# A relation layer on one core: coefficients and source rows prepared two steps ahead

**Profiler page.** How to read it: one execution, slowest core, us unless ns; L and a number is a source line. 1 busy time by engine, 2 the same in 40 slices (tenths; PEclk the granted TensorE clock), 3 DMA queues, 4 the chain that set the end, 5 groups by cost and what they waited for, 6 DMA issues and landing times.

```text
span 4203.1 us, 50478 instructions
## 1 busy us (share of the span) xinstructions
PE 3498.7 (83%) x16654; PEld 2388.5 (57%) x16745; DVE 2404.1 (57%) x4669; ACT 1139.8 (27%) x2797; POOL 2330.4 (55%) x2636
## 2 busy tenths in 40 slices
PE   3999999989999999999577777777767787887675
PEld 3899998955443454444255554555555554555454
DVE  7999999967776611012345454555454545455453
ACT  5999999930000001000111111111111111111110
POOL 5888888820266844420355555555555555555552
PEclk7999999999999999999777778777687777778776
DMA  6677777788899999998311111112111111112111
GB/s 184 194 206 205 207 208 208 203 269 276 245 268 260 288 277 284 299 302 293 94 47 48 49 51 48 53 51 55 50 53 48 53 50 53 47 52 57 48 52 30
DMA packets 496216, 605.91 MB, mean 144 GB/s; under 512 B 48096, under 2 KB 422276, under 8 KB 495860
## 3 DMA queue, kind: packets, MB, share of 16 engines
q1 hardware_dynamic: 442351, 511.25, 40.8%
q0 software_dynamic: 53600, 91.37, 8.4%
HBM read 434.03 MB, written 168.42 MB: 143 GB/s over the span
## 4 chain that ended last, share of the span: by engine, by line
PE 49%; ACT 16%; DVE 11%; issue 10%; another core or an unknown queue 6%; DMA 4%; DVEq 3%; POOL 1%; SPq 0%; POOLq 0%; ACTq 0%
PE PS L1177 21%; ACT arena L806 10%; PE PS L1243 8%; PE PS L1266 6%; ACT arena L822 5%; PE PS L1283 4%; DMA arena<-adjacency 4%; PE PS L1298 3%; DVE XT L1729 3%; PE PS L1222 2%; DVEq L1713 2%; PE PS L1064 1%; DVE H L1709 1%; PE PS L1275 1%
## 5 line engine op out<-in xcount | busy, mean ns | idle before, releaser
L758 POOL DMA_INDIRECT arena<-x_table,rec x1222 | 1161.8, 951 | 953.4 <-PE PS L1266 565.8
L1064 PE MATMUL PS<-arena 128*98 128x128 f32 x6272 | 761.3, 279 | 46.4 <-DVE arena L1459 13.0
L1064 PEld LDWEIGHTS PS<-arena 128*98 128x98 f32 x6272 | 708.2, 166 | 96.0 <-issue 50.6
L694 POOL TENSOR_SCALAR arena<-iota,H,arena 128x98 f32<-128x98 f32 x980 | 673.9, 701 | 91.6 <-PE PS L1064 88.9
L737 POOL DMA_INDIRECT sorted_records<-arena x346 | 419.1, 1211 | 524.2 <-PE PS L1177 459.6
L806 ACT ACTIVATE arena<-arena 128x98 f32<-128x98 f32 x1568 | 582.9, 686 | 12.7 <-DVE arena L1457 12.6
L1729 DVE TENSOR_TENSOR XT<-XT,PS 128x64 f32 x1222 | 269.0, 220 | 539.5 <-PE PS L1266 292.2
L1177 PE MATMUL PS<-arena,X 128*128 128x512 f32 (+1 forms) x1274 | 535.5, 574 | 33.3 <-DMA arena<-adjacency 32.7
L1283 PE MATMUL PS<-arena 128*128 128x336 f32 x728 | 314.8, 564 | 288.1 <-DVE XT L1729 171.4
L1177 PE MATMUL PS<-arena,H 128*128 128x512 f32 (+1 forms) x1274 | 523.7, 569 | 5.3 <-DMA arena<-adjacency 4.8
L822 ACT ACTIVATE arena<-PS 98x1024 f32<-98x1024 f32 x392 | 519.7, 1326 | 12.2 <-PE PS L1064 11.2
(11 more groups left out here) (259 smaller groups left out, 3152.5 us busy)
## 6 DMA issues: line engine op xcount, KB each, us to landing
arena<-adjacency SPq DMA_DIRECT2D x294, 768.0 KB
adjacency<-arena SPq DMA_DIRECT2D x196, 784.0 KB
arena<-adjacency SPq DMA_DIRECT2D x98, 832.0 KB
arena<-x_table,rec POOLq DMA_INDIRECT x1222
arena<-in_edge_type SPq DMA_DIRECT2D x279, 48.0 KB
arena<-in_edge_type SPq DMA_DIRECT2D x93, 64.0 KB
sorted_records<-arena POOLq DMA_INDIRECT x346
H<-x_table SPq DMA_DIRECT2D x12, 256.0 KB
```

Of the source, the lines that this page charges most:

```text
L694: last = nc.gpsimd.tensor_scalar(S1[:, r, :], iota[:, 0:M1], K1T[:, v:v + 1], WWT[:, v:v + 1], ALU.is_equal, ALU.mult)
L758: pool.indirect_dma_start(G[:, n % HELD_UNITS * UNIT_TILES + i, :], None, x1_d, bass.IndirectOffsetOnAxis(ap=SRC[:, t:t + 1], axis=0)).the ...
L1064: last = nc.tensor.matmul(bank(2 * q + j // 4, P, j % 4 * P)[0:M1, :], S1[:, r, :], S2[:, r, :], start=True, stop=True)
```

**Starting point.**

| what | us |
|---|---|
| median of three runs | 4166.0 |
| profiled execution | 4204.87 |
| its span | 4203.1 |
| PE busy in the span | 3498.7 (83%) |
| DVE busy | 2404.1 (57%) |
| POOL busy | 2330.4 (55%) |
| ACT busy | 1139.8 (27%) |

**Computes.**

```
hsrc = h[src]                      # gather a row of 128 per edge
coef = w_comp[etype]               # 32 relations x 8 bases
for b in range(8):
    msg = msg + hsrc @ weight[b] * coef[:, b][:, None]
msg = msg * norm                   # one number per edge
node_repr = segment_sum(msg, dst)  # add up by destination
out = layernorm(x + relu(node_repr + bias))
```

**Patch.**

- The coefficients of step s+2 are multiplied at the end of PE's step s; ACT copies them from PSUM bank 7 to SBUF (`coefficients_copied`, two buffers), and DVE's matrices read them there.
- The relation numbers of the sorted edges are stored to DRAM once, and each step SP loads them spread over 4 x 32 partitions (4 loads of 8 KB); one DVE comparison makes the zero-one matrix directly. PE's `relations` and ACT's `relations_copied` go.
- The source numbers of the sorted edges are stored to DRAM once, and each step SP loads a row spread over 128 partitions (128 KB). PE's `source_rows` and ACT's `rows_copied` go.
- PE's `sources` runs two steps ahead and in three parts (9, 6 and 6 matmuls).
- The ring's order becomes t0, w0 to w3, t1, turn of the next step. With four banks, t1 now waits until DVE has read out w0 of the same step; t0 waits for w2 of the step before; w1 for t1 of the step before; w3 for t0.
- PE's order in a step: t0, part 0 of sources(s+2), w0, w1, part 1, a block if one is full, w2, w3, t1, part 2, coefficients(s+2), turn of s+1.
- DVE's order: adds of t0, matrix(s+1), register loads, adds of w0 and w1, wide_matrix(s+1), adds of w2, w3 and t1, sources(s+3), loads for the next t0, relations(s+3). A finished chunk is summed and normalized at other places of the list, and written one step later.

The diff, cut to its core:

```diff
+SOURCE_PARTS = [(0, 3), (3, 5), (5, CLASS_BLOCKS)]
...
-    parts = [("tile", 0), ("tile", 1)]
+    if step == 0:
+        UNITS.append((0, "turn", 0))
+    UNITS.append((step, "tile", 0))
     if step < GROUPS:
-        parts = [("tile", 0), ("turn", 0), ("tile", 1)] + [("wide", i) for i in range(PER)]
-    UNITS += [(step, kind, i) for kind, i in parts]
+        UNITS += [(step, "wide", i) for i in range(PER)]
+    UNITS.append((step, "tile", 1))
+    if step + 1 < GROUPS:
+        UNITS.append((step + 1, "turn", 0))
...
+                        if n == 8 * NBLK - 6:
+                            sp.wait_ge(s_rown, 1)
+                            sp.dma_start(srow_d, SRCN).then_inc(s_rowd, 16)
+                            sp.dma_start(srel_d, RELN).then_inc(s_rowd, 16)
...
                 if s == 0:
-                    sp.wait_ge(s_sortcp, 3)
+                    sp.wait_ge(s_sortcp, 2)
+                    sp.wait_ge(s_rowd, 32)
+                    sp.wait_ge(s_hT, 2 * len(CHUNKS))
+                    sp.wait_ge(s_low, KEPT_CHUNK)
                 if s >= 2:
-                    sp.wait_ge(s_rel, 2 * (s - 1))
+                    sp.wait_ge(s_rel, marked_to(s - 2))
+                if s < GROUPS:
+                    first = group_of(s) * PER * P
+                    for c in range(PER):
+                        sp.dma_start(ETB2[s % 2][c * RELS:(c + 1) * RELS, :], bass.AP(srel_d.tensor, first + c * P, [[0, RELS], [1, P]])).then_inc(s_etb2[s % 2], 16)
...
+            def source_rows_spread(i):
+
+                if i >= 2:
+                    sp.wait_ge(s_st2, i - 1)
+                sp.dma_start(SROW[i % 2], bass.AP(srow_d.tensor, group_of(i) * PER * P, [[0, P], [1, PER * P]])).then_inc(s_srow[i % 2], 16)
...
+                if s < GROUPS:
+                    source_rows_spread(s)
                 types_spread(s)
...
+            def coefficients_copied(s):
+                act.wait_ge(s_coef, s + 1)
+                if s >= 2:
+                    act.wait_ge(s_c, 2 * (s - 1))
+                    act.wait_ge(s_c2, groups_to(s - 2))
+                n = (STEP_TILES + (PER if s < GROUPS else 0)) * BASES
+                nc.scalar.activation(COEF[s % 2][:, 0:n], bank(7, n), ACT.Copy).then_inc(s_coefc, 1)
...
-                if s + 2 < GROUPS:
-                    rows_copied(s + 2)
-                if s < GROUPS:
-                    turned_copied(s)
                 for n in events_in(s - 1):
                     block_taken(n)
                 for m in range(len(OUT_ORDER)):
                     if OUT_AT[m] == s - 1:
                         rooted(m)
+                if s + 2 < GROUPS:
+                    sources_copied(s + 2)
+                if s + 2 < STEPS:
+                    coefficients_copied(s + 2)
                 if s + 1 < GROUPS:
-                    sources_copied(s + 1)
-                if s + 2 < GROUPS:
-                    relations_copied(s + 2)
+                    turned_copied(s + 1)
...
+            def sources(i, part):
+                if part == 0:
+                    pe.wait_ge(s_st2, i + 1)
+                    if i:
+                        pe.wait_ge(s_gc, i)
...
+                begin, end = SOURCE_PARTS[part]
+                pe.wait_ge(s_low, CHUNK_OF[first + end - 1] + 1)
+                for j in range(begin, end):
+                    for a, rows_part in enumerate((XS[:, first + j, 0, :], XS[:, first + j, 1, :], LOW[:, first + j, :])):
+                        last = nc.tensor.matmul(bank(2), rows_part, ST2[i % 2][:, j, :],
                                                 start=(j == 0 and a == 0), stop=(j == CLASS_BLOCKS - 1 and a == 2))
-                last.then_inc(s_gs, 1)
+                if end == CLASS_BLOCKS:
+                    last.then_inc(s_gs, 1)
...
             for s in range(OUT_AT[-1] + 1):
                 if s < STEPS:
                     tiles_summed(s, 0)
-                if s + 1 < STEPS:
-                    coefficients(s + 1)
                 if s + 2 < GROUPS:
-                    source_rows(s + 2)
+                    sources(s + 2, 0)
                 if s < GROUPS:
-                    sources_turned(s)
+                    wide_summed(s, 0)
+                    wide_summed(s, 1)
+                if s + 2 < GROUPS:
+                    sources(s + 2, 1)
                 for n in events_in(s - 1):
                     block_multiplied(n)
-                if s + 1 < GROUPS:
-                    sources(s + 1)
+                if s < GROUPS:
+                    wide_summed(s, 2)
+                    wide_summed(s, 3)
                 if s < STEPS:
                     tiles_summed(s, 1)
-                if s < GROUPS:
-                    for c in range(PER):
-                        wide_summed(s, c)
                 if s + 2 < GROUPS:
-                    relations(s + 2)
+                    sources(s + 2, 2)
+                if s + 2 < STEPS:
+                    coefficients(s + 2)
+                if s + 1 < GROUPS:
+                    sources_turned(s + 1)
...
             def relations(s):
-                if s < GROUPS:
-                    if s:
-                        dve.wait_ge(s_relT, s)
-                    nc.vector.tensor_tensor(REL2, numbers(PER, RELS), spread(ET2[:, group_of(s), :], PER, RELS), ALU.is_equal)
-                dve.wait_ge(s_etb[s % 2], 64 * (s // 2 + 1) + (16 if s == STEPS - 1 else 0))
                 if s >= 2:
                     dve.wait_ge(s_coef, s - 1)
+                if s < GROUPS:
+                    dve.wait_ge(s_etb2[s % 2], 16 * PER * (s // 2 + 1))
+                    nc.vector.tensor_scalar(RELT2[s % 2], ETB2[s % 2], rel_of[:, 1:2], None, ALU.is_equal).then_inc(s_rel, 1)
...
-                dve.wait_ge(s_coef, s + 1)
-                coef = bank(7, STEP_TILES * BASES).rearrange("p (t b) -> p t b", b=BASES)
+                dve.wait_ge(s_coefc, s + 1)
+                coef = COEF[s % 2][:, 0:STEP_TILES * BASES].rearrange("p (t b) -> p t b", b=BASES)
...
+                dve.wait_ge(s_coefc, i + 1)
+                coef = COEF[i % 2][:, STEP_TILES * BASES:(STEP_TILES + PER) * BASES].rearrange("p (t b) -> p t b", b=BASES)
...
+            first = tile_heads(0, 0)
+            for s in range(OUT_AT[-1] + 3):
                 if KEPT_CHUNK + s < len(CHUNKS):
                     split(KEPT_CHUNK + s)
                 if s < STEPS:
-                    for j, base in enumerate(tile_heads(s, 0)):
+                    for j, base in enumerate(first):
                         tile_added(s, 0, j, base)
                 if s + 1 < STEPS:
                     matrix(s + 1)
+                if s < STEPS:
+                    wide, rest = wide_heads(s), tile_heads(s, 1)
+                for m in range(len(OUT_ORDER)):
+                    if OUT_AT[m] == s - 1:
+                        summed(m)
+                if s < GROUPS:
+                    wide_added(s, 0, wide[0])
+                    wide_added(s, 1, wide[1])
                 if s + 1 < GROUPS:
                     wide_matrix(s + 1)
-                if s + 2 < GROUPS:
-                    sources(s + 2)
-                if s + 2 < STEPS:
-                    relations(s + 2)
                 for n in events_in(s - 1):
                     if consumed(n) == "joined":
                         joined(n)
                 for m in range(len(OUT_ORDER)):
-                    if OUT_AT[m] == s - 1:
+                    if OUT_AT[m] == s - 2:
                         normalized(m)
                 if s < STEPS:
-                    rest_added(s)
+                    freed = events_to(s - 1, reused)
+                    if freed:
+                        dve.wait_ge(s_freed, freed)
+                    if s < GROUPS:
+                        wide_added(s, 2, wide[2])
+                        wide_added(s, 3, wide[3])
+                    for j, base in enumerate(rest):
+                        tile_added(s, 1, j, base)
                 for n in events_in(s):
                     if wraps(n):
                         wrapped(n)
-                for m in range(len(OUT_ORDER)):
-                    if OUT_AT[m] == s:
-                        summed(m)
+                if s + 3 < GROUPS:
+                    sources(s + 3)
+                if s + 1 < STEPS:
+                    first = tile_heads(s + 1, 0)
+                if s + 3 < STEPS:
+                    relations(s + 3)
```

More of the change, by code:

```diff
@@ L188, in groups_to, with marked_to @@
     return min(step + 1, GROUPS)
+def marked_to(step):
+    return 2 * (step + 1) + groups_to(step)
 def wraps_to(step, ring):
@@ L325, in regular @@
         PLACE = XT[:, 5368:5368 + STEP_TILES * SPAN].rearrange("p (t j) -> p t j", j=SPAN)
-        REL2 = XT[:, 4240:4304].bitcast(F16).rearrange("p (t r) -> p t r", r=RELS)
-        RELT2 = XT[:, 4304:4432]
+        ETB2 = [XT[:, 5504 + j * 64:5568 + j * 64].bitcast(F16) for j in range(2)]
+        RELT2 = [XT[:, 5632 + j * P:5760 + j * P] for j in range(2)]
```

(66 more changed lines are left out.)

35 lines of the change are left out of this document (9 added, 26 removed).

**After the run.** The edit saved 4.1% of the run time.

The changed kernel takes 3995.42 us (median of four runs, 3986.93 to 4005.17) against 4165.37 us: ratio 0.9593, interval 0.957 to 0.9616. Forecast were 4035 us in 3800 to 4240. The profiled execution took 4005.17 us, 199.7 us less than that of before; the medians differ by 170, since the profiled execution of before was 39.5 us above its median and that of after only 9.8 us above.

The account below looks back on a forecast made before the run. The kernel was taken as bound by waits, with PE's signals late during POOL's runs. Saving (22.45 - 21.0) x 90 = 130 us turns 4204.87 into 4074; less 38.9 for the median gives 4035 us, range 3800 to 4240.

Parts of the forecast that it names:

- What bounds the kernel: Steps of 22.45 us, bound by waits: PE's completion signals are seen late while POOL issues a long run of gathers.
- The coefficients' wait goes, w0 is late next, t1 behind it: DVE's 8.46 us wait before the matrix goes; w0 is held next, and t1 must wait for its add.
- Is the run held each time?: POOL's 13 gathers run unbroken if t0 is signalled by about +8.7 us: yes, nearly all steps held at 21.0 us.
- Half clock: PE needs up to 9 us before the next t0; the run breaks at 7: 19.3 to 21.5 us a step.
- none on the path: Sources in parts and work taken off PE and ACT: no gain counted once coefficients are early.
- 21.0 us for a held step: Step with 13 gathers in one run: hold 18.5, w0's add 0.50, t1 1.28, hand-overs 0.75 us.
- rival C: PE idles until w0 is added, so t1 meets a slow clock: 21.7 to 22.4 us a step, 4100 to 4160; chance 0.19.
- SP's loads cost nothing: SP's nine loads instead of four, 3.9 us a step, made two steps ahead and hidden: 0, bounds 0 and 2 us.
- Rival D: Late t0 breaks POOL's run, t1 is held in the second: 23 to 24.5 us a step, 4215 to 4350; chance 0.18.
- The shift from profile to median: Whole kernel: the median of runs taken as 38.9 us below the profiled execution, turning 4074 into 4035 us.
- the case with 13 gathers in nearly every run: Likeliest case, chance 0.40: nearly all steps held, 20.4 to 21.9 us each, 3980 to 4120 us.
- the 25.0 us pair of the prediction: Kernel before, step released at 2239.25: POOL stopped between its halves, no hold seen, 25.0 us to 2264.25.

Follow-up runs that it names:

- e4: Changed kernel with the first gather of each half left out from the sixth half on, 11 gathers a step: 3842.89 us, 0.9016 of the kernel before.
- e8: Changed kernel with the sources' 21 matmuls in one part between t0 and w0: 4224.63 us, 0.9916 of the kernel before.
- e9: Changed kernel with gathers of 64 rows, not 128, from the eleventh half on: 4054.02 us, 0.955 of the kernel before.
- e11: Kernel before with only POOL's 6 gathers waiting for the product after t0: 4047.83 us, 0.9527 of the kernel before.
- e2: Kernel before with only SP's loads of source rows and relations replacing PE's and ACT's work: 4224.59 us, 0.9919 of the kernel before.

**Why the prediction was right, and where not.**

- *What bounds the kernel*: right. That signals are late by the length of POOL's runs holds over e4, e8, e9 and e11.
- *The coefficients' wait goes, w0 is late next, t1 behind it*: right as a mechanism for the joined steps (waits of L1752, PE's t1 on L1752).
- *"Is the run held each time?"*: here it failed. "Yes, nearly all steps become held ones of 21.0 us" is 28 of 90. The prediction asked for t0's signal by +8.7 us, and took signals as late only from about 7 us into a run. Of the 45 separate steps whose 7 gathers begin a run, 44 have t0 executed by +8.7 and 26 by +6.1; yet their 6 gathers start at +10.2 (median), when the hold of the 7 has ended. Half clock, the alternative named there, is seen in t0 of only 18 of the 45; its 19.3 to 21.5 us came out as 19.2. The joined steps have t0 earlier, but not sharply so (executed by +3.3, median, +6.4 at most). What decides the join stays open. That the division of the sources bears on it (put at "none on the path") is shown by e8: 164 us.
- *21.0 us for a held step*: mis-sized. t1 took 2.82 and not 1.28 us in most, so 22.2: rival C's price within the held steps. The two errors have opposite signs: 28 x 21.8 + 62 x 19.5 us (the means) is 20.2 a step, where 21.0 was forecast.
- *SP's loads cost nothing*: right, a gain of 0.8% by themselves (e2), with the 160 KB a step raising the DMA share in the steps from 0.19 to 0.23 there. The Trainium skill, "Trainium Kernel Development and Optimization", Key Constraints, states that DMAs issued from SP and POOL run on the same 16 DMA engines and interleave. e2 shows no cost of that here.
- *Rival D* (two holds in a step): this is what most steps do, with t1 last as D said, and it is not slower. In the separate steps w0 is added at +15.0 (median) within the second run, t1 ends at +17.9, and the next 7 gathers start at +19.2, where D had 20.0 and more; the extra 3 us assumed there did not come. D's chance of 0.18 was for the right picture at the wrong price.
- *Rival C*: the granted clock was 0.5 in t1 of 21 of the 28 joined steps and of 16 of the other 62, as in the t1 of 2.82 us after 6.65 us of idleness; the t1 of 1.45 us in the step ahead had 1.0. The mean over the steps rose from 0.76 to 0.79. The Trainium skill, "TensorE: Matmul & The Clock Gate", A second HAM failure mode: psum-queue depth-cycling, says that PE pausing often between groups of matmuls makes the clock go up and down. The trace agrees as far as both levels are seen within a step.
- *The shift from profile to median* (-38.9 us) was of before's execution alone; of after it is -9.8. The profiled execution was forecast at 4074 us and took 4005, 69 less; the shift took 29 us too much, so the 4035 came out only 40 us above the median. That closeness is luck. It is luck too that the time fell into the range (3980 to 4120) of the case with 13 gathers in nearly every run: such runs did not come.

Left open: why completions wait for POOL's gathers at all, what decides whether a run breaks at 7, and how the late signals of the kernel before add up to its 22.45 us a step. In the 25.0 us pair of the prediction, PE works without a stop from 2246.89 until t1 ends at 2263.98, so there PE's own list set the end.

**What to carry to other kernels.**

Where GpSimd issues indirect DMAs in long runs, look at when a result was made and when its reader starts: if several readers start within 0.1 us of each other after a gap, ask what the other engine was issuing, and time the results that gate the path to fall ahead of the run or after it. Before reordering four engines, try the one wait that starts the run. Test each part of a change alone: here a part meant as filling (sources in three) was worth 164 us, the part meant as the gain (early coefficients) some 290 us, and one wait in the kernel before gave as much as all parts together; such shares do not add.

**What the runs showed of the hardware.**

Many of PE's completions that fell into a run of POOL's gathers were seen, by DVE, ACT and POOL alike, only some 1.42 us per gather after the run's start (10.0 us for 7, 18.5 for 13). Others, early in a run, were seen within it: t0 of the joined steps was added 5.0 to 9.2 us after the release. A gather of 64 rows holds as long as one of 128 (18.7 and 18.5 us for 13), though POOL's own issue is only 0.90 and 0.94 us busy. The same kernel took 4165 us in the first measurement and 4245 to 4268 on chips 6 and 13. For the changed kernel, 45 of the 55 us between the two traces lie ahead of the first step (2112.52 and 2157.96 us); that the chip makes the difference is not shown.
